# Layer 0: the loads of x issued by GpSimd, the stores of x1 and of the upward maxima by ScalarE

**Trace summary.** One profiled execution on the slowest core, in us unless ns is written; L12 is line 12 of the kernel. 1 busy time (PEld: TensorE's weight loads), 2 busy tenths in 40 slices (PEclk: granted clock), 3 DMA queues, 4 the chain that ended last, 5 costly groups with the idle time before them and its releaser, 6 DMA issues. The chain is left out here.

```text
span 7712.0 us, 192111 instructions
## 1 busy us (share of the span) xinstructions
PE 5393.3 (70%) x72024; PEld 2075.4 (27%) x72024; DVE 6474.9 (84%) x6987; ACT 2752.4 (36%) x3334; POOL 2639.0 (34%) x1812
## 2 busy tenths in 40 slices
PE   0002776777776776767676676678888888888888
PEld 0001222222222222222222222223333333333333
DVE  9997777777777677777777777689999999999999
ACT  0001544545444454444444444422222222222222
POOL 0001444444444444444444444422222222222222
PEclk9999888878887887888878887889999999999999
DMA  9994666666666666666666666599888888888886
GB/s 412 422 428 191 224 225 228 228 227 225 225 227 220 213 231 219 221 219 230 216 222 227 217 217 221 204 323 324 304 313 306 309 310 287 308 311 304 313 306 228
DMA packets 557866, 2040.83 MB, mean 265 GB/s; under 512 B 159424, under 2 KB 159808, under 8 KB 426096
## 3 DMA queue, kind: packets, MB, share of 16 engines
q1 hardware_dynamic: 474736, 1762.42, 64.6%
q0 software_dynamic: 82432, 268.70, 9.0%
HBM read 1208.47 MB, written 822.28 MB: 263 GB/s over the span
## 5 line engine op out<-in xcount | busy, mean ns | idle before, releaser
L602 PE MATMUL banks<-win,wa 32*32 32x512 f32 x32768 | 2613.9, 729 | 1188.5 <-DMA win<-maps 1157.2
L418 POOL TENSOR_TENSOR fs<-fs,xs 128x2048 f32<-128x2048 f32 x256 | 1162.1, 4539 | 2004.6 <-DVE ups_rows L550 2001.1
L566 DVE TENSOR_REDUCE pool_max<-xs 128x256 f32<-128x1024 f32 x512 | 600.4, 1214 | 1005.3 <-DMA xs<-in_x 1005.0
L612 PE MATMUL banks<-xs,w_mix_now 32*32 32x512 f32 x8192 | 1342.8, 718 | 95.4 <-DVE gated L575 62.6
L789 ACT ACTIVATE yt<-banks,st 128x512 f32<-128x512 f32 x1024 | 649.0, 685 | 1983.9 <-PE banks L827 1873.3
L602 PEld LDWEIGHTS banks<-win,wa 32*32 32x32 f32 x32768 | 896.9, 115 | 1578.9 <-issue 1533.5
L765 POOL DMA_DIRECT2D out_y<-yt x1024 | 604.3, 593 | 2048.1 <-ACT yt L789 2013.3
L439 ACT ACTIVATE banks<-banks,vecs 128x1024 f32<-128x1024 f32 x512 | 557.2, 1088 | 2079.9 <-PE banks L602 2079.9
L612 PE MATMUL banks<-gated,w_mix_now 32*32 32x512 f32 x8192 | 1233.3, 663 | 0.0
L425 POOL TENSOR_TENSOR pair_sum<-xs 128x1024 f32<-128x1024 f32 x256 | 602.2, 2352 | 982.5 <-DMA xs<-in_x 981.0
L550 DVE TENSOR_TENSOR ups_rows<-fs,ups_rows 128x512 f32<-128x512 f32 x1024 | 705.7, 689 | 31.4 <-POOL fs L418 5.1
(11 more groups left out here) (84 smaller groups left out, 5527.4 us busy)
## 6 DMA issues: line engine op xcount, KB each, us to landing
xa<-in_x SPq DMA_DIRECT2D x128, 2048.0 KB, 24.4
xs<-in_x SPq DMA_DIRECT2D x256, 1024.0 KB, 6.2
x<-fs SPq DMA_DIRECT2D x256, 1024.0 KB, 4.0
ups<-ups_rows SPq DMA_DIRECT2D x256, 1024.0 KB, 6.4
xt<-x SPq DMA_DIRECT2D x256, 1024.0 KB, 8.2
up<-ups SPq DMA_DIRECT2D x128, 2048.0 KB, 11.7
out_y<-yt POOLq DMA_DIRECT2D x1024, 256.0 KB, 9.0
win<-maps SPq DMA_DIRECT2D x2048, 64.0 KB, 3.2
```

Source lines behind the costliest of these rows:

```text
L418: pool.tensor_tensor(fs[:, v, :], fs[:, v, :], xs[:, v, :], ALU.add).then_inc(x1s, 1)
L602: last = pe.matmul(banks[lanes(a), 4 + 2 * e + g, :], wa[lanes(r), h, e, :], win[lanes(r), (u - ATTEND) % 2, place, SHIFTS * h:SHIFTS * h ...
L612: last = pe.matmul(banks[lanes(a), 2 * e + g, :], w_now[lanes(a), i, :], src[lanes(a), W * (2 * g + e):W * (2 * g + e + 1)], start=(i == 0 ...
```

**Old kernel.**

| what | value |
|---|---|
| time, median of 3 runs (lowest, highest) | 7781.2 us (7776.27, 7785.44) |
| the profiled execution's own time, its span | 7713.69 us, 7712.0 us |
| busy, share of the span: VectorE, TensorE, ScalarE, GpSimd | 84%, 70%, 36%, 34% |
| stage B, 3000 to 4000 us: strips | 59 |
| there, busy: VectorE, TensorE, ScalarE, GpSimd | 736.07, 699.17, 483.22, 466.64 us |
| there, DMA engines' mean busy share, granted TensorE clock | 0.64, 0.81 |
| there, SyncE waited for the map stores to land | 28.9 us in 52 waits |
| one sum of GpSimd (fs<-fs,xs), one pair_sum, one pool_sum | 4.54, 2.35, 1.04 us |
| one product, reduce, gate_in, ups_rows (4), pool_max (2), gated (2) on VectorE | 1.22, 2.31, 0.65, 2.76, 2.43, 2.55 us |
| from issue to landing, median: xs<-in_x, x<-fs, ups<-ups_rows | 6.2, 4.0, 6.4 us |
| the same for out_y<-yt, GpSimd's stores of 256 KB in stage C | 9.0 us |

**Computes.**

```python
xn = group_norm(x)                                  # 16 groups
m, a = max_2x2(xn), mean_2x2(xn)
gate = sigmoid((m + a) * mlp_w + 2 * mlp_b)
fs = conv1x1(concat(xn * upsample(gate), xn)) + conv_b
maps = concat(max_over_channels(fs), mean_over_channels(fs))
att = conv7x7(maps) + att_b
x1 = x + sigmoid(att) * fs
```

```python
v = group_norm(x1)
up, down = cummax(v, rows, reverse), cummax(v, rows)
right, left = cummax over columns, both ways
y = x1 + conv1x1(concat(v, down, up, right, left)) + b
```

**Change tried.** The loads of x move from SyncE to GpSimd, where the load for the next body stands right behind the sum that frees its slot. GpSimd's pair sums of a strip move one body later, ahead of the sum. The stores of x1 and of the upward maxima move from SyncE to the end of ScalarE's body.

```diff
@@ SyncE
-                        if got := stage(img, j, u, POOLED):
-                            at, t, n = got
-                            wait(sp, x1s, n - UNROLL + 1)
-                            passed(sp, passed_sp)
-                            sp.dma_start(xs[:, u, :].rearrange("p (r w) -> p r w", w=W),
-                                         x_rows[bass.ds(P * at, P), bass.ds(first_row(t), ROWS)]).then_inc(x_loaded[u], 16)
...
-                        if got := stage(img, j, u, SUMMED):
-                            at, t, n = got
-                            v = slot(u, SUMMED)
-                            sp.wait_ge(up_rows, ROWS * (n + 1))
-                            passed(sp, passed_sp)
-                            here = bass.ds(P * at, P), bass.ds(first_row(t), ROWS)
-                            sp.dma_start(x1_rows[here], fs[:, v, :].rearrange("p (r w) -> p r w", w=W)).then_inc(x1_stored[v], 16)
-                            sp.dma_start(up_dram[here], ups_rows[:, v % UPS]).then_inc(up_stored[v % UPS], 16)
@@ GpSimd
-                        if got := stage(img, j, u, ADDED):
+                        if got := stage(img, j, u, POOLED):
+                            at, t, n = got
+                            wait(pool, x1s, n - UNROLL + 1)
+                            pool.dma_start(xs[:, u, :].rearrange("p (r w) -> p r w", w=W),
+                                           x_rows[bass.ds(P * at, P), bass.ds(first_row(t), ROWS)]).then_inc(x_loaded[u], 16)
+
+                        if got := stage(img, j, u, POOLED + 1):
                             _, _, n = got
-                            v = slot(u, ADDED)
-                            pool.wait_ge(products_a, n + 1)
-                            pool.wait_ge(products_b, n + 1)
-
-                            wait(pool, up_rows, ROWS * n)
-                            pool.tensor_tensor(fs[:, v, :], fs[:, v, :], xs[:, v, :], ALU.add).then_inc(x1s, 1)
-
-                        if got := stage(img, j, u, POOLED):
-                            _, _, n = got
-                            rows = grw(xs[:, u, :])
-                            pool.wait_ge(x_loaded[u], 16 * (img * NJ + j + 1))
+                            v = slot(u, POOLED + 1)
+                            rows = grw(xs[:, v, :])
+                            pool.wait_ge(x_loaded[v], 16 * (uses(img, j, u - POOLED - 1, UNROLL) + 1))
                             wait(pool, pool_sums, n)
...
+
+                        if got := stage(img, j, u, ADDED):
+                            _, _, n = got
+                            v = slot(u, ADDED)
+                            pool.wait_ge(products_a, n + 1)
+                            pool.wait_ge(products_b, n + 1)
+
+                            wait(pool, up_rows, ROWS * n)
+                            pool.tensor_tensor(fs[:, v, :], fs[:, v, :], xs[:, v, :], ALU.add).then_inc(x1s, 1)
@@ ScalarE, at the end of its body
+                        if got := stage(img, j, u, SUMMED):
+                            at, t, n = got
+                            v = slot(u, SUMMED)
+                            act.wait_ge(up_rows, ROWS * (n + 1))
+                            passed(act, passed_act)
+                            here = bass.ds(P * at, P), bass.ds(first_row(t), ROWS)
+                            act.dma_start(x1_rows[here], fs[:, v, :].rearrange("p (r w) -> p r w", w=W)).then_inc(x1_stored[v], 16)
+                            act.dma_start(up_dram[here], ups_rows[:, v % UPS]).then_inc(up_stored[v % UPS], 16)
```

More of the change, by code:

```diff
@@ L409, in body @@
                     def body(img, j, u):
+                        if got := stage(img, j, u, POOLED):
[8 more added lines that the diff above has]
+                            pool.wait_ge(x_loaded[v], 16 * (uses(img, j, u - POOLED - 1, UNROLL) + 1))
+                            wait(pool, pool_sums, n)
+                            pool.tensor_tensor(pair_sum[:, :, :], rows[:, :, 0], rows[:, :, 1], ALU.add).then_inc(x_pair_sums, 1)
+                            pool.wait_ge(x_pair_sums, n + 1)
+                            wait(pool, gate_ins, n)
+                            pairs = pair_sum[:, :, :].rearrange("p g (w d) -> p g w d", d=2)
+                            pool.tensor_tensor(pool_sum[:, :, :], pairs[:, :, :, 0], pairs[:, :, :, 1], ALU.add).then_inc(pool_sums, 1)
                         if got := stage(img, j, u, ADDED):
```

**Forecast.** SyncE's issuing was taken as the bound: its round falls from 16.95 by 1.7 to 15.25 us, 435 us over 256 strips, less about a fifth for contention, giving 7430 us, 7320 to 7650 in 8 of 10 cases.

**Effect.** Slower: a run takes 1.0% more time than it did.

The kernel takes 7864.9 us (median of 4 runs, 7849.49 to 7866.3) against 7779.07 us before. The ratio is 1.0103, with a 95% interval of 1.0087 to 1.0119: slower by 1%, where 4.5% faster was forecast. The profiled execution of after has a span of 7862.8 us, the one of before 7712.0 us. The last window load was issued at 5032.9 us before and at 5178.8 us after, so 146 us of the 151 us between the two traces lie ahead of layer 1. But 151 us is more than the 86 us between the medians: the execution of before that was traced took 7713.7 us where the runs of the same kernel beside the changed one took 7779.1 us. It is like the 7710.2 us that the kernel before took on a second chip, where the last three experiments ran. What the trace of before differs by from a trace of the first chip therefore holds up to 68 us, or 0.26 us a strip, that the change did not bring.

The account below looks back on a forecast made before the run.

Parts of the forecast that it names:

- SyncE's issuing sets the pace of layer 0: SyncE's queue: 16.95 us a strip, issuing almost without a pause and coming late to the load of x.
- two stores off SyncE's round: SyncE, between window loads and map stores: without the two stores the 2.04 us gap shrinks to some 0.6, about 1.4 saved.
- mostly covers the time in which the maps land: SyncE's x load (0.99 us) fills landing time the next window loads wait for anyway; moving it gives perhaps 0.3 us.
- a fifth of the gain: Taken off the 435 us gain over 256 strips for contention of the big transfers with the small map stores.
- The rivals: From the held-load experiment, on GpSimd: software queue as such, 7800 us or more; order of the sums, about 7865 us.
- The strongest way to the other side: GpSimd's loads and ScalarE's stores delay map stores 2 us, late pool sums delay gate and products; 17.3 us a strip, 7870 us; slower 0.11.
- the chains over the other engines: Outside SyncE: upward maxima chain 13 us a strip, GpSimd 12 us, ScalarE busy 8.2 us; all shorter than SyncE's round.

Follow-up runs that it names:

- the last three experiments: Changed kernel with GpSimd's load held for the map stores, 7588.08 us; with load from ScalarE, 7977.6; only stores moved, pair sums late, 7420.57; before 7710.21.

**Why the forecast of 7430 us was wrong.**

The forecast was 4.5% faster, with 7320 to 7650 us as its range; the kernel became 1.0% slower and took 7865 us.

**Right: SyncE's issuing sets the pace of layer 0.** The changes in its round came back in the time. Between the kernel with both moves and the one with the stores alone the round differs by 1.54 us, times 256 strips 394 us, and the measured times differ by 397 us (7864.9 and 7468.0).

**Right: two stores off SyncE's round are worth about a microsecond a strip.** With the stores alone moved to ScalarE the kernel took 7468 us where the kernel before took 7781 us, ratio 0.960. The forecast had 1.4 us a strip; the measured times give 1.2 us (313 us over 256 strips). In the traces the round fell by 1.0 us (16.93 to 15.93), but the execution of before that was traced was 68 us faster than the median. The gap between window loads and map stores shrank by 1.3 us, the map stores' issue by 1.5 us, and 1.8 us went back: the window loads took 0.8 us longer to issue, and the gap ahead of them grew by 1.0 us.

**The step that failed: that the load of x "mostly covers the time in which the maps land", so that its move gives 0.3 us a strip.** The sum saw the load only as an issue that fills the landing time of the map stores, and put all contention of the big transfers with them at a fifth of the gain, 87 us or 0.34 us a strip. Both were wrong in size, and the first in sign. The last map store of a strip landed 1.6 us after its issue before and 3.6 us in the changed kernel; with the stores alone moved it was 2.6 us (means), so about half of the growth came with the load. With the load of x and GpSimd's sums moved alone the kernel took 7928.5 us, 147 us more than before. Moved on top of the stores, that part cost 397 us, 1.55 us a strip instead of a gain of 0.3.

**The main cause is the moment of the load.** SyncE had issued the load of x behind the map stores. GpSimd issues it as soon as the buffer is free, which in 97% of the rounds was ahead of the map stores, by a median of 3.8 us; as it takes 7.8 us to land, it was still on its way when the first of them were issued. The window loads must wait until those small stores (8 KB each) have landed, and SyncE has nothing else to issue in that wait: in all kernels they started 0.3 us (median) after the last landing. With the stores moved alone the gap from the last map store's issue to the window loads was 3.13 us, the load's issue within it; with the load moved too it was 4.01 us, though that issue was out of it, and the last small store landed after 3.6 us instead of 2.6. The best proof is a wait: GpSimd's load was held back until the map stores of the round had landed, so that it started with the window loads (0.5 us after their start instead of 3.4, and 12.8 us instead of 9.8 us before the last of the next map stores). Its place in GpSimd's body and the moment of the sum behind it changed with that, all else stayed as in the changed kernel. This kernel became 1.6% faster than before (7588.1 against 7710.2 us, ratio 0.984, interval 0.982 to 0.986) instead of 1.0% slower, and the last small store landed after 2.9 us. The stores are not innocent either: with them alone moved, rounds in which the second was issued over 8 us before the last small store had a gap of 2.17 us (114 rounds), those with less 4.06 us (120).

The rivals do not explain it. GpSimd's software queue is not needed for the loss: issued from ScalarE, in its hardware queue behind the two stores, the load made the kernel 3.5% slower than before (7977.6 against 7710.2 us). There it also came 3.3 us nearer to the last map store, so that run does not weigh one queue against the other; it shows the moment. Rounds with the load issued over 8 us before the last map store had a mean gap of 2.30 us ahead of the window loads, rounds with less than 4 us one of 8.36 us. The new order of GpSimd's sums is no cause either: with it, and with the load on SyncE, the ratio was 0.962, beside 0.960 with the old order. And the bytes count: with a quarter of each load of x left, all issues and waits kept, the kernel took 7597.9 us, 267 us less than with whole loads.

The Trainium skill, page "DMA: Bandwidth & Descriptors", section "Queues, rings and completion order", says that each DMA engine takes turns between the queues that have work for it, a packet at a time. With that rule the traces agree: a load in another queue is not kept behind SyncE's stores, and the last map store landed 1.6 us after its issue with the load behind it in SyncE's queue, and 3.6 us with load and stores in other queues. That the turns themselves are what delays the stores is inferred; no run here separates them from other ways of sharing. The same page, section "Issuing engines are not separate DMA queues", says that issuing from several engines saves only the issuing sequencer's time, "which is usually small relative to the DMA itself". The traces agree on the size: in one round before the change the issues of the two stores took 0.36 and 0.50 us, and their median landings were 4.0 and 6.4 us. As SyncE's issuing was the pace, moving them still saved 313 us. For the load the move saved nothing and cost 397 us, and there the measurement decides.

**The strongest way to the other side, late landing of the map stores with late pair sums at 7870 us and a chance of 0.11, is what happened in its first half.** Its price of 2 us a strip for the landing was what the traces show (1.6 to 3.6 us on average). Its second half did not happen: VectorE waited only 8.2 us in 1000 for the late sums. That the time was right to 5 us is in part luck: the window loads took 0.9 us longer to issue and the map stores 1.1 us less, neither was in that account, and the two nearly cancelled.

**Right: the chains over the other engines stayed shorter than SyncE's round.** VectorE no longer waited for x, GpSimd spent 0.55 us on the issue of a load (0.6 was forecast) and still waited 462.7 us in 1000 for VectorE.

**Open:** holding the load gave half of the loss back (1.010 to 0.984, with 0.960 or 0.962 for the load on SyncE). Against SyncE's load with the same late sums the round with the held load is 0.7 us longer, 0.44 us of it in the gap ahead of the window loads, and VectorE waits 156.9 us in 1000 for x instead of 65.5. Whether that is GpSimd's queue or the moment, which is still ahead of the map stores, was not taken apart. So the hold shows the moment to be worth about half of the loss, and the other half stays open.

**What to carry to other kernels.**

A large transfer that is not urgent should be issued so that it does not run beside small stores which a serial loop waits for; issued as soon as its buffer is free, it can cost more than the issue slot it saves. If one engine's issuing is the pace, move away what nothing in its round waits for, but judge each transfer by what else is on its way at its new moment, and try each move by itself: here one half gave 4%, and the other on top of it cost 5%. A landing time read from a trace holds for the order of transfers in that trace alone.

**What the runs showed that was not expected.**

- A small store's issue depends on what is queued ahead of it. Each of the four mean_rows stores took SyncE a median of 0.95 us while the two 1 MB stores stood ahead of them in its own queue, and 0.27 us with those in ScalarE's queue:

```profile
L389 SPq DMA_DIRECT2D maps<-mean_rows x1024: 252/946/1407, 721.0 to 5014.0; - x171
```

(the stores by tile of the kernel before: ns min/median/max), and with only the stores moved

```profile
L380 SPq DMA_DIRECT2D maps<-mean_rows x1024: 252/268/1326, 718.9 to 4760.7; - x171
```

- The load of x costs 147 us when moved by itself and 397 us when moved beside the stores: the two moves are not additive (-313 and +147 would give -166, and +86 was measured).
- Cutting the two stores to a quarter of their bytes gave 512 us, yet left the gap ahead of the window loads at 3.98 us (4.01 before the cut); it shortened only the issues. In the shorter round the load of x had come nearer to the map stores (5.4 us before the last of them instead of 9.8), and with it the gap grew: 2.43 us where it was over 8 us ahead, 5.12 us under 4 us. A change that shortens a round also moves the transfers of the other engines within it.
